# One more sequence computed densely, one fewer routed, in the second feed-forward block

**Profile.** The page is one execution under the profiler, slowest core; times in us unless marked ns, Lnnn a source line. Parts: engine busy times, 40 slices in busy tenths (PEclk is TensorE's granted clock), DMA queues, the critical chain, the costliest instruction groups (busy, mean ns, idle before and its releaser), DMA issues. The chain is left out here.

```text
span 1049.5 us, 20627 instructions
## 1 busy us (share of the span) xinstructions
PE 996.3 (95%) x6637; PEld 566.6 (54%) x6637; DVE 816.3 (78%) x2227; ACT 850.1 (81%) x1237; POOL 530.6 (51%) x627
## 2 busy tenths in 40 slices
PE   5899999899999999999999999999999999999996
PEld 3677777633332488843233333332338887777774
DVE  6799999957667677757778777877638876999887
ACT  4565554399999999989999999999999986666654
POOL 4656777744444200035776777774311000788785
PEclk9999999999999999999999999999999999999999
DMA  6443222000043244311111111113323461344442
GB/s 203 145 146 129 102 100 101 16 19 19 19 116 87 69 138 144 121 56 29 37 36 37 37 39 34 38 37 107 102 71 126 162 203 73 114 136 136 144 159 78
DMA packets 58335, 96.20 MB, mean 92 GB/s; under 512 B 8579, under 2 KB 29195, under 8 KB 58227
## 3 DMA queue, kind: packets, MB, share of 16 engines
q1 hardware_dynamic: 47266, 73.64, 21.4%
q0 software_dynamic: 9728, 19.94, 6.4%
q10 hardware_dynamic: 1234, 1.30, 0.4%
HBM read 58.46 MB, written 36.39 MB: 90 GB/s over the span
## 5 line engine op out<-in xcount | busy, mean ns | idle before, releaser
L1883 ACT ACTIVATE probs<-ps 128x1024 f32<-128x1024 f32 x344 | 337.3, 1145 | 8.9 <-PE ps L1651 7.8
L1607 POOL DMA_INDIRECT found<-tiles,home x152 | 151.3, 995 | 247.8 <-ACT sums L1883 120.3
L1595 POOL DMA_INDIRECT sorted<-xn,slot x152 | 152.7, 1005 | 126.8 <-ACT probs L1883 77.6
L1088 ACT ACTIVATE high<-ps 128x512 fp32r<-128x512 f32 x208 | 121.0, 594 | 85.8 <-PE ps L682 81.9
L1666 PE MATMUL ps<-probs,value 128*32 128x512 f32 x1376 | 183.3, 604 | 2.1 <-ACT probs L1883 1.6
L1883 ACT ACTIVATE sums<-ps 128x1024 f32<-128x1024 f32 x168 | 175.1, 1145 | 1.0 <-PE ps L1651 0.2
L1651 PE MATMUL ps<-shared 32*128 32x512 f16 x1024 | 140.6, 384 | 9.3 <-ACT probs L1883 2.8
L928 DVE SCALAR_TENSOR_TENSOR low<-ps,high 128x512 fp32r<-128x512 f32 x208 | 132.8, 680 | 13.2 <-ACT high L1088 12.7
L1169 POOL TENSOR_TENSOR sums<-sums 128x512 f32<-128x512 f32 x71 | 92.6, 1304 | 46.6 <-DVE sums L951 40.2
L1651 PEld LDWEIGHTS ps<-shared 32*128 32x128 f16 x1024 | 37.9, 91 | 136.8 <-ACT probs L1883 74.0
L696 PE MATMUL ps<-high,weights 128*128 128x512 f32 x208 | 84.4, 406 | 9.3 <-DVE sums L951 9.2
(11 more groups left out here) (193 smaller groups left out, 1890.2 us busy)
## 6 DMA issues: line engine op xcount, KB each, us to landing
probs<-gates SPq DMA_DIRECT2D x28, 512.0 KB, 3.9
found<-sorted SPq DMA_DIRECT2D x52, 256.0 KB, 2.6
tiles<-sums SPq DMA_DIRECT2D x52, 256.0 KB, 2.0
wide<-gates SPq DMA_DIRECT2D x24, 512.0 KB, 3.9
sorted<-zeros SPq DMA_DIRECT2D x16, 512.0 KB, 4.2
out<-X SPq DMA_DIRECT2D x16, 256.0 KB
sorted<-xn,slot POOLq DMA_INDIRECT x152, 2.3
found<-tiles,home POOLq DMA_INDIRECT x152
```

Of the source, the lines that this page charges most:

```text
L1088: nc.scalar.activation(high[:, third(m), c, :], ps[:, hidden_bank(m, c), :], ACT.Relu).then_inc(sm["f_high"], 1)
L1595: nc.gpsimd.indirect_dma_start(sorted_rows[group_of(q)], bass.IndirectOffsetOnAxis(ap=slot[:, q % XNS, k, j:j + 1], axis=0), xn[:, rows_sl ...
L1607: nc.gpsimd.indirect_dma_start(found[:, q % 2, k, j, :], None, tile_rows[group_of(q)], bass.IndirectOffsetOnAxis(ap=home[:, q, k, j:j + 1] ...
L1883: nc.scalar.activation(ring[ring_at(n)], ps[:, score_banks(n), :], ACT.Exp, scale=SCORE).then_inc(sm["a_probs"], 1)
```

**Starting point.**

| | before |
|---|---|
| median of 3 runs | 1051.77 us (1051.28 to 1053.62) |
| the profiled execution | 1051.28 us, span 1049.5 us |
| TensorE busy | 996.3 us, 95% |
| ScalarE busy | 850.1 us, 81% |
| VectorE busy | 816.3 us, 78% |
| GpSimd busy | 530.6 us, 51% |
| mean granted clock of TensorE | 0.996 |

**Reference program.**

```python
def ffn(x, Wg, bg, W1, b1, W2, b2):                # x: 8192 tokens x 128
    probs = softmax(x @ Wg + bg)                   # 8 experts
    w, idx = top_k(probs, 2)
    w = w / sum(w)
    comb = sum(one_hot(idx, 8) * w[..., None], axis=1)
    h = relu(einsum('nd,edh->enh', x, W1) + b1)    # 256 hidden
    y = einsum('enh,ehd->end', h, W2) + b2
    return einsum('end,ne->nd', y, comb)
x = x + 0.5 * ffn(layernorm(x))
x = x + attention(layernorm(x))                    # over each sequence, softmax over 512 keys
x = x + 0.5 * ffn(layernorm(x))
```

**Change tried.**

`NJOBS` goes from (9, 10) to (9, 9): in the second block seven sequences go densely and nine are routed. With it the number of tiles of the second stream falls from 27 to 25, the gathers from 80 to 72, and the last routing job ends one sequence of attention earlier (`LAST`). The tables are dealt anew: ten gathers per whole sequence in place of 14, and VectorE takes the totals of experts 2 and 5 in place of 1, 3 and 5. The stores of the finished sequences follow. With nine sequences, the scratch of `group_homes` fits where the first group has it.

```diff
--- before.py
+++ after.py
@@ -35,7 +35,7 @@
 
 
 
-NJOBS = 9, 10
+NJOBS = 9, 9
 MOST = max(NJOBS)
 GROUP = 0, NJOBS[0], sum(NJOBS)
 WHOLE = S - NJOBS[0]
@@ -49,7 +49,7 @@
 XNS = 5
 LOW = -3.0e38
 EARLY = 5
-LAST = NJOBS[0] - EARLY - 1, 14
+LAST = NJOBS[0] - EARLY - 1, 13
 RUSH = LAST[0] + 1, LAST[1] + 1
 TILED = WHOLE - 2
 PAUSE = 4 * TILED
@@ -59,13 +59,12 @@
 LAST_SENDS = 2, 4, 6, 8, 10, 12, 14, 16
 
 
-COLLECTS = [(2, 2, 1, 2, 2, 2, 1, 2)] * 5 + [(2, 2, 2, 2, 2, 0, 0, 0)]
-ADDED = {(0, 7): 0, (1, 0): 1, (1, 4): 2, (1, 5): 3, (2, 0): 4, (2, 1): 5, (2, 5): 6, (2, 6): 7, (3, 1): 8, (3, 2): 9,
-         (3, 6): 10, (3, 7): 11, (4, 2): 12, (4, 3): 13, (4, 7): 14, (5, 0): 15, (5, 4): 16, (5, 5): 17}
-STORED = (0,), (1,), (2, 3), (4, 5)
-
-ADDS = 1, 3, 5
-LAST_ADDS = 1, 3, 5, 6, 7
+COLLECTS = [(1, 2, 1, 1, 1, 2, 1, 1)] * 5 + [(2, 2, 1, 1, 2, 2, 1, 1), (2, 2, 2, 2, 2, 0, 0, 0)]
+ADDED = {(1, 1): 0, (1, 3): 1, (2, 0): 2, (2, 1): 3, (2, 7): 4, (3, 0): 5, (3, 5): 6, (3, 6): 7, (4, 3): 8, (4, 4): 9,
+         (5, 1): 10, (5, 2): 11, (5, 7): 12, (6, 0): 13, (6, 4): 14, (6, 5): 15}
+
+ADDS = 2, 5
+LAST_ADDS = 2, 5, 6, 7
 
 
 F32, F16, I32 = mybir.dt.float32, mybir.dt.float16, mybir.dt.int32
@@ -534,12 +533,11 @@
                 spread_gates(n)
                 if n >= WHOLE + 2:
                     store_whole(n - 2)
-                    for q in STORED[n - WHOLE - 2]:
-                        store_sorted(GROUP[1] + q)
+                    store_sorted(GROUP[1] + n - WHOLE - 2)
             store_sorted(SORTED - 4)
             store_sorted(SORTED - 3)
+            store_sorted(SORTED - 2)
             store_whole(JOBS - 2)
-            store_sorted(SORTED - 2)
             store_sorted(SORTED - 1)
             store_whole(JOBS - 1)
             sp.wait_ge(sm["stored"], 16 * S)
@@ -1449,8 +1447,7 @@
 
             n = NJOBS[y] * TOPK * J
             slots = slotf[:, 0:NJOBS[y], :, :].rearrange("p n k j -> p (n k j)")
-            room = probs[:, 0, :, :].rearrange("p o t -> p (o t)") if y else pairs[0]
-            beyond = room[:, 0:n * (E - 1)].rearrange("p (n e) -> p n e", e=E - 1)
+            beyond = pairs[0][:, 0:n * (E - 1)].rearrange("p (n e) -> p n e", e=E - 1)
             if step == 0:
                 nc.vector.tensor_tensor(beyond, slots.unsqueeze(2).to_broadcast([P, n, E - 1]),
                                         K[:, START + 1:START + E].unsqueeze(1).to_broadcast([P, n, E - 1]), ALU.is_ge).then_inc(sm["g_placed"], 1)
```

**Outcome.** Run time went up by 1.0%.

| | before | after |
|---|---|---|
| median | 1052.88 us (1051.28 to 1053.62, 5 runs) | 1063.71 us (1062.70 to 1063.91, 5 runs) |
| span of the profiled execution | 1049.5 us | 1060.2 us |
| TensorE busy | 996.3 us | 1009.6 us |
| VectorE busy | 816.3 us | 820.5 us |
| GpSimd busy | 530.6 us | 531.8 us |

The changed kernel is slower: ratio 1.0101, 95% interval 1.009 to 1.0112, or +10.8 us.

The account below looks back on a forecast made before the run. It took ScalarE's exponentials to bound attention, tile loads the stream and VectorE the dense phase. Dense phase +18.2 us, tiles -7.3, about 1 less for attention and bookkeeping: 1061.5 us, range 1056 to 1068.

Parts of the forecast that it names:

- The direction and the sum: Whole kernel: slower by over 0.2% at chance 0.93; +18.2 - 7.3 = +10.9 us, less about 1 us, giving 1061.5 us.
- 24.0 us a sequence: Second block's dense phase: estimated period of a sequence after the change, where 25.2 to 27.8 us stood before.
- VectorE orders the dense phase: Second block's dense phase: VectorE, busy 24.0 to 24.9 us of 25.2 to 27.8 us per sequence, sets its pace.
- A stretch was misread: Start of the dense phase before: 23.4 us, taken as the stretch before routed adds begin, supporting 24.0 us per sequence.
- The work taken off VectorE: Per dense sequence, VectorE loses one running-total add (0.684 us) and about one routed add (0.723 us).
- The tiles: Second block's tile stream: two of 27 tiles go, at about 3.66 us each, minus 7.3 us.
- Lighter attention and bookkeeping: Attention between the feed-forward blocks and the shorter bookkeeping on the sort: may give about 1 us less.
- Late gathers: Near the end, gathers that held up ScalarE for 6.5 us before were counted on to come in time.
- The way to the other side: Dense phase freed of GpSimd's gathers at 2.75 us per expert: 149 us with tail, about 1049 us; chance of faster 0.04.
- The row it was weighed against: Dense phase before: TensorE alone busy 21.9 us in the lightest sequence, so 2.75 us per expert needs nearly all slack gone.

Follow-up runs that it names:

- its five variants: Changed kernel with: old dealing, 1067.28 us; VectorE's adds at 8 columns, 1059.35; 10 matmuls per expert, 1058.74; GpSimd's totals at 8 columns, 1056.76; only totals as before, 1062.14.
- the one variant of the kernel before: The kernel before with GpSimd's totals of the second block's dense sequences cut to 8 of 512 columns: 1041.32 us, ratio 0.9891.

**Why the prediction was right, and which of its steps were not.**

**The cause of the outcome.** A seventh dense sequence costs about a full period of TensorE, and the two tiles saved do not pay for it. With GpSimd's running totals in this phase cut to 8 of 512 columns in both kernels, periods of whole sequences fell to 24.3 to 24.7 us, and to 25.1 us in two, with TensorE busy in all or nearly all of it. The phase then took 133.98 us in the kernel before and 158.72 us in the changed one: 24.74 us for the sequence. The new dealing also lowered what the phase loses by GpSimd's wide totals, from 10.36 us (144.34 - 133.98) to 5.76 us (164.48 - 158.72). And the phase starts 9.44 us sooner, 7.90 of them by the two tiles. 24.74 - 4.60 - 9.44 = +10.70 us, the difference of the spans 1060.2 and 1049.5. These are differences of single executions; the same stage of kernels that do not differ in it varies by about 1 us from one execution to the next.

**The direction and the sum were right.** The prediction held that one more dense sequence would add some 18.2 us, that two tiles and lighter bookkeeping would take off 7.3 and 1, and gave 1061.5 us. Measured: +20.1 us and -9.4 us, 1063.7 us. Both terms were too small, by 1.9 and 1.1 us, and with opposite signs, so that the sum is nearer than its terms. The dense phase had been estimated at 24.0 us a sequence, which is near the floor of TensorE but was argued from VectorE; that the size came out was in part luck.

**"VectorE orders the dense phase" was wrong.** This step was read off VectorE being busy 24.0 to 24.9 us of periods of 25.2 to 27.8. With VectorE's adds cut to 8 columns in the changed kernel two of four periods came to 24.34 us, TensorE busy in all of it, the other two stayed at 25.13, and the kernel gained only 4.4 us. In the kernel before, GpSimd's adds alone cut to 8 columns, with all of VectorE's work kept, brought 11.4 us and periods of 24.40, 24.65 and 24.40 us. TensorE sets a floor; nearly all of what lay above it in the kernel before came with GpSimd's wide totals. VectorE is close behind as a limit: with 16 of TensorE's matmuls per sequence left out, worth 3.7 us, the periods fell by only 0.3 to 1.0 us.

**Two ways lead from GpSimd to TensorE, and the prediction named neither.** One is VectorE being held up inside its instructions, so that the scaling that frees TensorE's PSUM bank comes late. The other is GpSimd being late in its own queue, behind its gathers: in the period of 27.78 us before, ScalarE waited 1.66 us for GpSimd's term of the row normalisation and TensorE 1.18 us for ScalarE's rows, beside 1.71 us for the scaling. In the dense phase before, TensorE waited 5.4 us for the scaling and 1.6 us for the rows; with GpSimd's totals cut it was 0.7 us and less than 0.2. How much of the 10.36 us each way costs was not tried apart.

**The busy share misled because it contains the time held up.** A sign of it stood in the trace of the kernel before. Its dense phase has one compare of 128x256 at 416 ns and the next, of the same size, at 1524 ns:

```profile
L866 DVE TENSOR_TENSOR cent<-lg 128x256 f32<-128x256 f32 x4 | 6.1, 1524 | 0.0
L865 DVE TENSOR_TENSOR cent<-lg 128x256 f32<-128x256 f32 x4 | 1.7, 416 | 0.0
```

With GpSimd's adds narrow the slow one took 424 ns. Being held up costs nothing by itself: the changed kernel's period of 24.32 us, which is at TensorE's floor, holds such a compare of 1.51 us too. A VectorE add of only 8 columns was on record for 1.59 us beside a GpSimd add of 1.30 us, and for 0.15 us without one. The Trainium skill, on its page "SBUF — State Buffer", section "Who interferes with whom", says that a VectorE instruction with two SBUF inputs contends with a GpSimd instruction that reads SBUF, and that the order of issue decides which of the two blocks. With that rule the traces agree: the routed adds (both inputs in SBUF) went from 854 to 689 ns when GpSimd's adds were cut, while the scaling that reads PSUM and one SBUF tile stayed at 741 to 743 ns. The Trainium skill's page "Perfetto Trace Analysis", section "Identifying the Most-Contended Engine", takes the engine of highest occupancy for the one to work on, and judges TensorE by the work it does against its peak and by the busy share of its weight loads. Here that picks VectorE (24.0 to 24.9 us of the whole periods before, against 19.1 us of weight loads), and the measurement decides otherwise: part of VectorE's occupancy was waiting for GpSimd.

**A stretch was misread.** The prediction took the first 23.4 us of the dense phase for the lightest sequence of eight experts, without routed adds, and leaned on it for 24.0 us as the coming period. That stretch holds seven experts (VectorE scales seven outputs in it, and 104 matmul records stand against 119) and two routed adds, one of them the add of 1.75 us that stalls TensorE. So it was 3.35 us per expert, as slow as the rest, where the floor is 24.34 / 8 = 3.04. The periods after the change averaged 25.33 us (101.33 / 4), not 24.0. The first stretch itself fell to 21.54 us, its floor, and one stretch, of 24.32 us, reached that of a whole sequence. The phase to the end came to 164.5 us where 162.5 were forecast. It had been counted as 53 experts after 45; VectorE scales 52 outputs there after 44.

**The work taken off VectorE was priced as if it added up.** The prediction counted one running total less for VectorE per sequence as time gained. With only the totals put back as before, VectorE taking three per sequence, the periods were the same to 0.01 us and the time 1062.1 us. With gathers and routed adds dealt as before as well it was 1067.3 us, with a period of 27.6 us back. The thinner dealing of gathers and routed adds is what gave back 3.6 to 5.1 us, by both ways: TensorE's wait for the scaling fell from 4.1 to 1.9 us and its wait for ScalarE's rows from 2.8 to 1.2 us.

**The tiles.** Two tiles were put at 7.3 us. From the fourth to the last load it was 7.90 us less in the changed kernel, and 7.3 to 7.7 us less in its five variants, so the term was right to within what executions differ by.

**Lighter attention and bookkeeping.** They were put at 1 us. The fourth load of the stream came 1.10 us sooner, but 0.75 us of it is there when attention starts, where ScalarE's first exponential of this part comes at 205.44 us against 206.19. That is scatter: in the variants of the changed kernel it starts at 205.3 to 206.3 us, and in the one variant of the kernel before at 207.4. From there to the fourth load it was 573.96 us before and 573.61 after, with 573.6 to 574.0 in the variants. So attention gave some 0.35 us, which is within that scatter, and the way from the last load into the dense phase another 0.44.

**Late gathers.** The prediction counted on the gathers near the end coming in time. ScalarE's wait for them near the end was 6.5 us and is 4.9 us, so they still come late, and the last stretch is hardly shorter (41.61 against 42.35 us); with no gathers there it was 39.35 us. The granted clock in that stretch was 0.91 after, against 0.95 before and 0.92 without gathers.

**The way to the other side.** The prediction's way to a faster kernel asked for 2.75 us per expert. TensorE's floor of 3.04 us, met by a whole sequence to within 0.01 us in the changed kernel and in four of the other kernels, rules it out: with GpSimd's totals cut the changed kernel still took 1056.8 us. The row it was weighed against said so already: TensorE busy for 21.89 us there, over seven experts, is 3.13 us each.

**What to carry to other kernels.**

To price one more unit of work in a phase, find the period at which the engine that does it has no gaps, here 24.34 us, and count separately what lies above it; the second part is what a new dealing can change. Before calling an engine the limit by its busy time, compare the mean of each instruction with another of the same shape: a compare at 1524 ns beside its twin at 416 ns says that "busy" is waiting. Then follow each idle time of the engine that sets the floor back to its source: here two different chains ended at the same GpSimd. And count the instructions of a stretch before taking it for a period.

**What the runs showed of the hardware that was not expected.**

GpSimd's adds and VectorE's two-SBUF-input instructions take turns, and the one that is held up waits inside its own recorded time: an add of 8 columns on VectorE was on record for 1.59 us, and GpSimd's add of 8 columns, 0.21 us in the median, for 0.65 us when VectorE's add of 0.73 us had begun 0.14 us ahead of it. The recorded starts do not always tell which one is held up: that VectorE add of 1.59 us starts 0.25 us ahead of GpSimd's. Gathers did not do this: in the kernel before, the routed adds that overlap only gathers took 0.68 to 0.69 us. Taking GpSimd's adds down to 8 columns was worth 11.4 us in the kernel before, though GpSimd was busy in only half of the span.
